# Gamma in a second out product, the residual and its row sums on VectorE, embeddings and squares on ScalarE, the remainders of B and C on TensorE

**Profile.** The page is one execution under the profiler, slowest core; times in us unless marked ns, Lnnn a source line. Parts: engine busy times, 40 slices in busy tenths (PEclk is TensorE's granted clock), DMA queues, the critical chain, the costliest instruction groups (busy, mean ns, idle before and its releaser), DMA issues. The chain is left out here.

```text
span 2686.8 us, 37764 instructions
## 1 busy us (share of the span) xinstructions
PE 2361.2 (88%) x12483; PEld 1497.1 (56%) x12483; DVE 2228.8 (83%) x2304; ACT 2058.0 (77%) x4606; POOL 2162.1 (80%) x1004
## 2 busy tenths in 40 slices
PE   7798898988989988988989898998885479999997
PEld 4444555545555554555555455555442278888887
DVE  1799999999999999999999999999999885222222
ACT  2789988899999999899889999999986463333333
POOL 0599999999999999999999999999998314544432
PEclk9999999999999999999999999999986589999999
DMA  3445555555555555555555555555443035766654
GB/s 110 115 122 135 132 131 120 118 131 138 130 124 118 118 118 135 122 133 130 135 119 119 136 132 132 122 118 118 118 112 87 19 109 190 232 222 220 218 182 156
DMA packets 164569, 361.07 MB, mean 134 GB/s; under 512 B 17457, under 2 KB 88697, under 8 KB 156952
## 3 DMA queue, kind: packets, MB, share of 16 engines
q1 hardware_dynamic: 152504, 329.59, 48.6%
q0 software_dynamic: 11872, 29.07, 3.3%
HBM read 292.28 MB, written 68.52 MB: 134 GB/s over the span
## 5 line engine op out<-in xcount | busy, mean ns | idle before, releaser
L1600 DVE TENSOR_TENSOR_SCAN arena<-banks,arena 128x788 f32<-128x788 f32 x768 | 1339.9, 1778 | 1.4 <-ACT banks L733 1.0
L541 POOL TENSOR_TENSOR arena<-arena 128x1576 f32<-128x1576 f32 x384 | 1242.6, 3260 | 23.7 <-DVE arena L1600 22.9
L733 ACT ACTIVATE banks<-arena,neg_a 128x392 f32<-128x392 f32 x1536 | 839.1, 580 | 95.2 <-DVE arena L1600 84.6
L1589 DVE TENSOR_TENSOR arena<-arena,banks 128x1576 f32<-128x1576 f32 x320 | 565.7, 1768 | 24.5 <-PE banks L1130 14.5
L1146 PE MATMUL banks<-arena,gather_q 128*32 128x394 f32 x3072 | 341.8, 526 | 22.5 <-POOL arena L541 21.7
L1093 PE MATMUL banks<-arena,v_lo 128*128 128x394 f32 x768 | 293.2, 526 | 8.9 <-ACT arena L816 8.0
L1852 DVE TENSOR_TENSOR arena<-banks,arena 128x384 f32<-128x384 f32 (+1 forms) x57 | 30.2, 530 | 325.4 <-PE banks L1471 325.4
L693 POOL DMA_INDIRECT out_tokens<-arena x106 | 107.2, 1011 | 231.0 <-DVE arena L1867 207.3
L1072 PE MATMUL banks<-wtok,arena 128*99 128x192 f32 x1536 | 264.5, 329 | 13.9 <-DMA arena<-in_x 11.5
L1072 PEld LDWEIGHTS banks<-wtok,arena 128*99 128x99 f32 x1536 | 249.3, 167 | 35.9 <-issue 30.3
L1040 ACT ACTIVATE arena<-banks 128x256 f32<-128x256 f32 (+1 forms) x57 | 21.1, 370 | 281.9 <-PE banks L1437 281.9
(11 more groups left out here) (272 smaller groups left out, 4103.2 us busy)
## 6 DMA issues: line engine op xcount, KB each, us to landing
arena<-delta_du_scratch SPq DMA_DIRECT2D x384, 394.0 KB, 10.6
arena<-in_w_pack SPq DMA_DIRECT2D x57, 1155.0 KB, 5.3
delta_du_scratch<-arena SPq DMA_DIRECT2D x96, 394.0 KB, 3.5
arena<-in_x SPq DMA_DIRECT2D x32, 1176.0 KB, 10.5
rows_scratch<-arena SPq DMA_DIRECT2D x32, 297.0 KB
rows_scratch<-arena SPq DMA_DIRECT2D x32, 294.0 KB
arena<-in_b SPq DMA_DIRECT2D x57, 96.0 KB, 5.2
arena<-in_conv_w SPq DMA_DIRECT2D x1, 2304.0 KB, 11.0
```

Source lines behind the costliest of these rows:

```text
L541: pool.tensor_tensor(v[:, :, :], v[:, :, :], c_rep[(NG * n + u % NG) % CREPS].unsqueeze(1).to_broadcast([P, NQ, N2]), ALU.mult).then_inc(s ...
L733: ins = act.activation(o, d, ACT.Exp, scale=neg_a[:, c:c + 1])
L1589: dve.tensor_tensor(hb[(UNITS * n + u) % BUFS][:, :, :], rep[m][:, :, 1, :], ps_b[:, 0:N2].unsqueeze(1).to_broadcast([P, NQ, N2]), ALU.mul ...
L1600: dve.tensor_tensor_scan(v, decay[k % 2], v, 0.0, ALU.mult, ALU.add).then_inc(s_scan, 1)
```

**Starting point.**

| what | value |
|---|---|
| median of three runs | 2686.87 us (2685.8 to 2687.75) |
| the profiled execution: its time, its span | 2688.49 us, 2686.8 us |
| busy in the whole span: PE, DVE, ACT, POOL | 2361.2, 2228.8, 2058.0, 2162.1 us |
| one pass of the loop, from the first B product of a pair (1093.35 us) to that of the next (1155.61 us) | 62.26 us |

**Task.**

```python
h = einsum('bnd,ed->bne', patches, W) + b            # embedding, 768 -> 192
h = concatenate([cls_tok, h], axis=1)                # 197 rows per image
xin = layernorm(h)
x_inner, z = split(xin @ W_in)                       # 384 + 384
x_conv = silu(conv(x_inner, 4 taps) + conv_b)
B, C = split(x_conv @ W_x)                           # 16 states each
delta = softplus(x_conv @ W_dt + b_dt)
for t:  h_t = exp(delta_t * A) * h_{t-1} + (delta_t * x_t) * B_t
        y_t = sum over 16 states of h_t * C_t
y = (y + D * x_conv) * silu(z)
out = y @ W_out                                      # 384 -> 192
h = h + (out - mean(out)) * rsqrt(var(out) + 1e-5) * gamma + beta
# then layernorm(h), the router (192 -> 8), and the routed experts, added to h
```

**Modification.** The out product is made twice per pair: once with the centred weights, for the squares alone, and once with centred weights times gamma (`wog`, made once). VectorE takes the second product from PSUM, multiplies by the reciprocal deviation and adds the residual, with the row sums in the same instruction. ScalarE squares the first product straight from PSUM, squares the finished rows (in place of VectorE's statistics), and takes the embeddings from PSUM with their row sums; the embedding's bias and the class row come through a matmul over two rows. The remainders of B and C, by which they are split into three bf16 parts, come through a product with minus the identity that accumulates in the bank. GpSimd loses three steps. Most steps get new places in the lists, and the order of the bank uses (`K_OF`) is new.

```diff
@@ GpSimd
-            def last_bc(n, r):
-                pool.tensor_tensor(bcf, bcf, bc3[r], ALU.subtract).then_inc(s_bclast, 1)
-            def apply_gamma(n):
-                pool.tensor_tensor(ob[:, :, :], ob[:, :, :], gam[:, :].unsqueeze(1).to_broadcast([H0, 4, DIM]),
-                                   ALU.mult).then_inc(s_gam, 1)
-            def add_residual(n, r):
-                pool.tensor_tensor(rows[r][:, :, 0:DIM], rows[r][:, :, 0:DIM], ob[:, :, :], ALU.add).then_inc(s_h2, 1)
@@ ScalarE
+            def embed(n, r, o, b, first=False):
...
+                    ins = act.activation(h[r][:, c, :], kbank(TOKS[b], o)[0:H0, f * DIM:(f + 1) * DIM], ACT.Copy,
+                                         accum_out=sum1[:, c:c + 1])
-            def copy_out(n, o, b):
...
-                act.activation(ob[:, 2 * b:2 * b + 2, :].rearrange("p f d -> p (f d)"), kbank(OUT[b], o)[0:H0, 0:2 * DIM],
-                               ACT.Copy).then_inc(s_oev, 1)
-            def out_squares(n, r):
...
-                    ins = act.activation(rows[r][:, c, DIM:2 * DIM], ob[:, c, :], ACT.Square, accum_out=sq2[:, c:c + 1])
+            def out_squares(n, r, o, b):
...
+                    ins = act.activation(rows[r][:, c, DIM:2 * DIM], kbank(OUT[b], o)[0:H0, f * DIM:(f + 1) * DIM], ACT.Square,
+                                         accum_out=sq2[:, c:c + 1])
+            def row_squares(n, r):
...
+                act.activation(neg3[:, :], sum3[:, :], ACT.Copy, scale=-1.0 / DIM).then_inc(s_neg3, 1)
...
+                    ins = act.activation(rows[r][:, c, DIM:2 * DIM], rows[r][:, c, 0:DIM], ACT.Square, bias=neg3[:, c:c + 1],
+                                         accum_out=sq3[:, c:c + 1])
-            def out_norm(n):
...
-                    ins = act.activation(ob[:, c, :], ob[:, c, :], ACT.Copy, scale=rs2[:, c:c + 1])
@@ TensorE
+                    pe.matmul(v[0:H0, f * DIM:(f + 1) * DIM], tok_pick[:, f, :], tok_rows[:, :], start=True, stop=False)
...
+            def less_first(n, r, o):
+                pe.wait_ge(s_gev, 10 * n + TAKEN[BC])
+                pe.matmul(kbank(K_OF[BC], o)[:, 0:N2], minus, bc3[r], start=False, stop=True,
+                          skip_group_check=True).then_inc(s_bcrest, 1)
+            def less_second(n, r, o):
+                pe.wait_ge(s_bcmid, n + 1)
+                pe.matmul(kbank(K_OF[BC], o)[:, 0:N2], minus, bc3[r], start=False, stop=True,
+                          skip_group_check=True).then_inc(s_bclast, 1)
+            def scaled_product(n, o, b):
...
+                v = kbank(OUTG[b], o)
+                for f in range(2):
+                    c = b * L + f * HSTEP
+                    for k in range(MB):
+                        mm = pe.matmul(v[0:H0, f * DIM:(f + 1) * DIM], y[:, k, c:c + H0], wog[:, k, :], start=(k == 0),
+                                       stop=(k == MB - 1))
+                mm.then_inc(s_ogmm, 1)
@@ VectorE
-            def embed(n, r, o, b, first=False):
...
-                    ins = dve.scalar_tensor_tensor(out=h[r][:, c, :], in0=kbank(TOKS[b], o)[0:H0, f * DIM:(f + 1) * DIM], scalar=1.0,
-                                                   in1=tok_bias[:, f, :], op0=ALU.mult, op1=ALU.add, accum_out=sum1[:, c:c + 1])
-            def stats(n, src, st, mv, s_in, count, s_rs, s_st, s_mv):
...
-                    ins = dve.bn_stats(st[:, c, :], src(c))
...
-                    ins = dve.bn_aggr(mv[:, c, :], st[:, c, :])
-            def rest_bc(n, r, o):
...
-                dve.tensor_tensor(bcf, kbank(K_OF[BC], o)[:, 0:N2], bc3[r], ALU.subtract).then_inc(s_bcrest, 1)
+            def add_residual(n, r, o, b):
...
+                    ins = dve.scalar_tensor_tensor(out=rows[r][:, c, 0:DIM], in0=kbank(OUTG[b], o)[0:H0, f * DIM:(f + 1) * DIM],
+                                                   scalar=rs2[:, c:c + 1], in1=rows[r][:, c, 0:DIM], op0=ALU.mult, op1=ALU.add,
+                                                   accum_out=sum3[:, c:c + 1])
@@ the order of the bank uses
-        K_OF = (20, 1, 21, 12, 8, 7, 4, 15, 13, 14)
-        OUT, TOKS, FT = (5, 6), (9, 10), (17, 19)
-        BT, CS, ROUTE = (11, 16), (22, 0, 2, 3), 18
+        K_OF = (23, 0, 24, 15, 5, 6, 4, 16, 8, 11)
+        OUT, TOKS, FT = (7, 12), (9, 10), (19, 21)
+        BT, CS, ROUTE = (17, 18), (22, 1, 2, 3), 20
+        OUTG = (13, 14)
```

More of the change, by code:

```diff
@@ L164, in build @@
         h2_hi = carve(P, 4, H0)
-        st1, st3 = (carve(H0, 4, 6) for _ in range(2))
-        mv1, mv3 = (carve(H0, 4, 2) for _ in range(2))
+        sum3, neg3, sq3, var3 = (carve(H0, 4) for _ in range(4))
         sq2, var2 = (carve(H0, 4) for _ in range(2))
@@ L433, in _ @@
         def _(sp):
-            for f in range(2):
-                sp.dma_start(tok_bias[:, f, :], tok_b.partition_broadcast(H0)).then_inc(s_bias, 16)
+            sp.dma_start(tok_rows[:, :], tok_b.partition_broadcast(2)).then_inc(s_bias, 16)
             sp.dma_start(wtok[:, :, :], tok_w).then_inc(s_wtok, 16)
             sp.dma_start(patches[:, :, :, 1:L], x[0]).then_inc(s_patch, 16)
-            sp.wait_ge(s_bias, 32)
-            sp.dma_start(tok_bias[0:1, 0, :], cls_tok).then_inc(s_clsrow, 16)
+            sp.wait_ge(s_bias, 16)
+            sp.dma_start(tok_rows[0:1, :], cls_tok).then_inc(s_clsrow, 16)
             sp.dma_start(raw_win, w_inx).then_inc(s_taps, 16)
@@ L645, in body @@
                             router_consts()
-                    if 0 in on and u == 1:
+                    if -2 in on and u == 0:
+                        centre_rows(i - 2)
+                    if 0 in on and u == 2:
+                        fill_rows(i, r)
+                    if 0 in on and u == 2:
                         bx_pool(i, 5)
-                    if 0 in on and u == 1:
-                        fill_rows(i, r)
-                    if 1 in on and u == 5:
+                    if 1 in on and u == 4:
                         softplus_sum(i + 1)
@@ L657, in body @@
                         make_du(i + 1, o)
-                    if 2 in on and u == 6:
+                    if 0 in on and u == 5:
+                        bx_pool(i, 9)
+                    if 2 in on and u == 7:
                         centre_front(i + 2)
[L660 to L667, removed]
             pool.wait_ge(s_pool0, POOL0)
@@ L742, in normalise @@
                     ins.then_inc(s_out, 1)
+            def embed(n, r, o, b, first=False):
+                if n == 0 and not first:
+                    return
+                if b == 0:
+                    need(act, s_hbeta, n - 1)
+                act.wait_ge(s_tokmm, 2 * n + b + 1)
+                for f in range(2):
+                    c = 2 * b + f
+                    ins = act.activation(h[r][:, c, :], kbank(TOKS[b], o)[0:H0, f * DIM:(f + 1) * DIM], ACT.Copy,
+                                         accum_out=sum1[:, c:c + 1])
+                ins.then_inc(s_h, 1)
             def front_squares(n, r):
@@ L794, in out_deviation @@
                 act.wait_ge(s_var2, n + 1)
-                need(act, s_onorm, n)
+                need(act, s_resid, 2 * n)
                 act.activation(rs2[:, :], var2[:, :], ACT.Exp, scale=-0.5).then_inc(s_rs2, 1)
-            def out_norm(n):
-                act.wait_ge(s_rs2, n + 1)
-                for c in range(4):
-                    ins = act.activation(ob[:, c, :], ob[:, c, :], ACT.Copy, scale=rs2[:, c:c + 1])
-                ins.then_inc(s_onorm, 1)
             def row_norm(n, r):
@@ L907, in body @@
                         decays(i, k)
+                    if 0 in on and k == 0:
+                        copy_c(i, r, o, 0)
+                    if -2 in on and k == 0:
+                        row_squares(i - 2, r)
+                    if -2 in on and k == 1:
+                        row_deviation(i - 2)
                     if 1 in on and k == 1:
                         copy_product(i + 1, o, o, 0)
[L910 to L915, removed]
                     if -2 in on and k == 2:
                         row_norm(i - 2, r)
-                    if 0 in on and k == 2:
-                        copy_c(i, r, r, 1)
                     if 0 in on and k == 3:
                         keep_b(i, 0)
+                    if 1 in on and k == 3:
+                        copy_product(i + 1, o, o, 2)
                     if 1 in on and k == 4:
@@ L933, in body @@
                         exp_ln_tables()
+                    if 0 in on and k == 5:
+                        copy_c(i, r, r, 3)
                     if 1 in on and k == 6:
                         copy_product(i + 1, o, r, DT + 2)
-                    if -1 in on and k == 6:
+                    if 1 in on and k == 7:
+                        copy_product(i + 1, o, r, DT)
+                    if 1 in on and k == 8:
+                        copy_product(i + 1, o, r, DT + 1)
+                    if 1 in on and k == 9:
+                        softplus_exp(i + 1)
@@ L937, in body @@
```

(190 more changed lines are left out.)

296 lines of the change are left out of this document (105 added, 191 removed).

**After the run.** The kernel now needs 0.67% less time.

The changed kernel takes 2669.1 us (median of four runs, 2665.6 to 2671.73) against 2687.31 us: ratio 0.9933, 95% interval 0.9921 to 0.9944. It is faster by 18 us, where 42 us were forecast.

The account below looks back on a forecast made before the run. VectorE was taken to set the loop's pace: 2.05 us less per pass, 66 us over 32 passes, about a third lost to waits, leaving 1.3 us per pass, 42 us. Predicted 2645 us, range 2605 to 2690.

Parts of the forecast that it names:

- VectorE sets the pace and is relieved by 2.05 us per pass: In the loop VectorE, busy 635.35 of 640 us, loses 3.3 us per pass and gains 1.2; net 66 us over the loop.
- The waits eat about a third, 1.3 us per pass are kept, 42 us in all: In the loop, waits for the fuller TensorE and ScalarE take about a third of VectorE's 2.05 us gain per pass.
- TensorE would need 62.1 us in a pass of 60.2, by closer packing it may just fit: TensorE's added products, an estimated 6.2 us on 55.9 per pass; closer packing hides the ends of isolated matmuls.
- ScalarE gains 2 us, is near 97% busy, and the two decay buffers get short: ScalarE per pass: eight squares or copies of some 0.44 us added, four scalings and two copies gone, two decay buffers ahead.
- VectorE will sometimes wait for the spread B: In the loop, VectorE sometimes waits for B spread by the nearly full TensorE; no separate size given.
- The way to the other side: TensorE's 62.1 us plus about 1.3 us of waits limits the loop, ending near 2725 us; slower had chance 0.20.

**Why the forecast was wrong.**

**The main cause.** Per pass, one round of the main loop, the change takes 1.72 us from VectorE's list and gives 1.06 us back as waits, and an ordinary pass went from 62.21 to 61.60 us (the two figures make 0.66, the pass 0.61). 0.67 us of the waits are TensorE's: the work put on it stands in a run of 21 us without a gap, and at its end VectorE waits for a state sum. Cutting 2.75 us of the second product out of that run brought the pass to 60.90 us, leaving out the 2.25 us of the bias product 60.87 us; cutting 2.65 us of convolution outside the run only 61.45 us. The other 0.39 us arises on VectorE itself, where two scans directly follow the product that they read; that is read from its timeline, and no run moved them apart.

**Point by point.**

- *VectorE sets the pace and is relieved by 2.05 us per pass.* The direction is right, the size too large. Busy times were summed; read from start to start in VectorE's timelines of before and after, the steps that went took 3.06 us instead of 3.3 (embeddings 1.07, statistics and aggregations 1.53, subtraction 0.46), and the four residual steps take 1.34 instead of 1.2. The list shrank by 1.72 us.
- *The waits eat about a third, 1.3 us per pass are kept, 42 us in all.* This step failed. The waits take 1.06 us of 1.72, well over half, where 0.75 of 2.05 were allowed, and 0.61 us per ordinary pass were kept; the kernel became 18 us faster, not 42. The forecast saw the TensorE waits and gave them no place; where the work stands in TensorE's order decides, as the two kinds of cut show. The scans' waits for their own product were not seen at all.
- *TensorE would need 62.1 us in a pass of 60.2, by closer packing it may just fit.* It is busy 631.63 of 640 us, 60.8 us of a pass of 61.60. The second product was sized right (4.1 us for 4.3), the bias product too low (2.25 us for 1.4).
- *ScalarE gains 2 us, is near 97% busy, and the two decay buffers get short.* Mis-sized: its busy time per pass rose by 0.7 us (from 581.86 to 594.63 in 640 us, with shorter passes), it is 93% busy, and leaving out three of the four row squares left the pass at 61.60 us.
- *VectorE will sometimes wait for the spread B.* True, for 0.13 us per pass; the state sum is the larger wait.
- *The way to the other side: TensorE's strict order becomes the limit, and passes take 63.4 us.* The engine and its order were the right place to look, but they took 0.67 us of each pass, not enough to make it longer than before.
- *The clock was not thought of.* The kernel before had nine dips to half clock from 300 to 1900 us, the changed one two; the rarer long passes gave about 7 of the 23.7 us gained in 27 passes. Without that the change would have brought less still.

Open stays why the clock falls in just these passes: nearly all falls come behind the router's small products or a long wait of TensorE, but what would prevent them no run shows. Nor was it tried to place the same work elsewhere in TensorE's order, or another step between the two products and their scans.

**What to carry to other kernels.**

When work moves from the pacing engine to one that is 90% busy, look up where in that engine's order it will stand and which event of the pacing engine comes behind it: 2.25 us inside such a run cost 0.73 us per pass, 2.65 us outside it 0.15. Idle time in an ordered list is not room: TensorE had 10% of it in the kernel before, and 3.7 us more in its out product cost 3.0, since ScalarE waits for that product and the decays come late. And judge by the pass without disturbances and by their number apart, since the median mixes them.

**What the runs showed of the hardware.**

- Less work on TensorE made the kernel slower: with two thirds of the second out product and the whole bias product left out, 28 dips of the granted clock to 0.5 came in 1600 us, and 2683.55 us against 2669.1, although neither cut alone did that (8 and 4 dips). Twenty of the 28 begin in or right behind a wait of TensorE of 2.3 to 2.6 us. The other eight, all twelve of the single cuts, both of the changed kernel and eight of nine of the kernel before come directly behind the router's products of eight columns and the transposes.
- A fp32 matmul over only two rows of weights, 192 columns wide, takes 0.28 us per instruction in the run of embeddings (24.8 us for 88), where each pair stands between products over 128 rows; one over 128 rows takes 0.17 (45.3 for 264). Whether the two rows or the change between the two kinds cost this isn't shown.
- A scan that reads the product directly ahead of it on VectorE starts 0.18 to 0.21 us later than a step that doesn't. The Trainium skill, "VectorE: DVE Perf Modes", section "The DRAIN you can't avoid", has a chain of copies in which a semaphore after each costs nothing extra; in these rows a wait for the result of the step just ahead does cost, and the measurement decides.
